# Moving the small FFN of three token chunks into the cross-attention loop of a one-core decoder layer

## The chip, the cores and the metric

The kernel runs on one core of one Trainium2 chip. The time is that of one execution in microseconds (us). Engines are named as in the profile: PE multiplies matrices and turns tiles (PEld is its weight load), ACT applies functions, DVE and POOL do vector work, and SP issues DMAs.

## The reference

The layer takes x (2048 tokens of 256 numbers) and a context (1601 rows of 192 numbers) and adds three branches to x, each on a normalised copy:

```
x = x + attn(layernorm(x))             # one head of 128, scores of cos and sin of angles
x = x + xattn(layernorm(x), ctx)       # 16 heads of 16, then relu(out @ W1 + b1) @ W2 + b2
x = x + moe(layernorm(x))              # 8 experts, each token to its best one
xattn: out = softmax(q k / 4) v ; h = relu(out @ W1 + b1) ; return h @ W2 + b2     # 256 -> 512 -> 256
moe:   logits = x @ Wr + br ; idx = argmax ; gate = softmax(logits)[idx]
       out = gate * (gelu(x @ W1[idx] + b1[idx]) @ W2[idx] + b2[idx])              # 256 -> 1024 -> 256
```

"The FFN" below is the 256 to 512 to 256 network at the end of `xattn`; the experts of `moe` are another thing.

## The kernel before, in words

The tokens stand in 16 tiles of 128, four tiles to a chunk, so there are chunks 0 to 3 (`NQ` = 4, `TPC` = 4). All matrix work is in float32 or in split 16-bit parts. Each engine has its own program, and semaphores order them. There are three stages.

**Lead-in.** Normalisation, the projections, and the first two chunks of self-attention.

**The cross loop.** 208 steps, `for k in range(STEPS + 2)`: step k is one tile of 128 context rows (13 of them, `MT`), one group of four heads (4, `NG`) and one chunk (4), the context tile fastest. In a step PE makes scores in two halves (L749, `c_scores`), ACT takes the exponential of each half, 128x1024 (L1101, `exp_cross`), and PE multiplies the exponentials of two steps before by the values (L763, `c_values`). The scores go through three pairs of PSUM banks: half i waits for the exponential of half i - 3. After each 13 steps DVE copies the accumulated bank (L1406) and PE turns it (a `ct` job, L692), DVE divides by the row sums (L1318 to L1325) and signals `c_xo`. Between the two halves of a step PE may run one **side job**, a piece of the self-attention of chunks 2 and 3: `ss`, `sv`, `den`, `wo`, `turn`, `q`. `work_order` writes out by hand which job stands at which step. The jobs share one PSUM bank, so each waits until the one before it was read (`side_read`). The last job before the change is at step 135; from 136 on a step holds at most a `ct`. ACT and DVE walk the same list and take their part of a job in its order. At the end of a chunk's self-attention a norm chain (L1204 to L1230) runs on DVE.

**The final stage.** DVE makes a flag that says whether an exponential went out of range, PE spreads it (L782), and every engine branches on it; the branch holds a slow general path that is not entered with these inputs. Then, chunk by chunk (`f_turn`, `f_up`, `f_down`, `f_turn3`, `f_logits`, `f_rank`): PE turns the chunk's attention output (L818), multiplies by W1 (L828), ACT applies relu (L1146), PE multiplies by W2 (L837), DVE adds to the residual (L1499) and runs the norm chain, PE turns the result (L849), makes the router's logits (L862), DVE chooses an expert (`choose`, L1446 to L1463), PE counts ranks with two matmuls (L872, L873), and DVE places the tokens (`place`, L1472 to L1483). `rsqrt_norm` signals `xn3_ok`, upon which SP stores the chunk's normalised rows and residual rows to DRAM (`x_rows`, L439 and L440). Once all four chunks are placed, DVE works out the blocks of the experts (from L1515), PE makes a table (L898), POOL gathers rows by it (L524), and 21 blocks of 128 tokens go through the experts (L913, L924, L934), POOL scattering the results (L529).

SP loads the experts' weights in its own order: the first half of W1 (`w1(0)`, 4 MB, L410) once the last `sv` job is made, the second half (`w1(1)`) when the cross loop has ended, then seven parts of W2 (`w2`, 1 MB each, L431), then the row stores of the chunks, then the last part of W2 (its place holds the FFN's own W2 until the FFN has ended) and the output biases (L451).

```
L769      for k in range(STEPS + 2):           # PE's loop; ACT and DVE walk the same steps
              c_scores(k, 0); c_values(k - 2); side jobs of step k; c_scores(k, 1)
```

Of the kernel before, what the change touches and what calls it, by code (L numbers as in the profile page):

```python
# [7 lines left out]
F32 = mybir.dt.float32  # L8
# [60 lines left out]
LEAD_UNITS = 2  # L69
VALUES_AT = ((0, 2), (2, 7), (7, MT))  # L70


def work_order():
# [59 lines left out]
def layer(nc, a, out):  # L133
    ctx = ExitStack()
    with ctx:
# [11 lines left out]

        x_rows = nc.dram_tensor("x_rows", [T, 2 * D], F32, kind="Internal").ap()
# [40 lines left out]
        lmean = sb("lmean", [P, TPC * E])[:, :].rearrange("p (t e) -> p t e", e=E)  # L189
# [22 lines left out]
        v_s = w1e[:, 8192:10240].rearrange("p (t n) -> p t n", t=NT)  # L212
        wo_s = w1e[:, 10240:10496]
# [30 lines left out]
        xn3T = vbuf[:, 2048:3072].rearrange("p (k n) -> p k n", k=KD)  # L244
# [11 lines left out]
        lg = vbuf[:, RV + 392:RV + 424].rearrange("p (t e) -> p t e", e=E)  # L256
        tile_i, bl_i = vbuf[:, RV + 424:RV + 440], vbuf[:, RV + 440:RV + 464]
        cum = [vbuf[:, RV + 464 + 12 * i:RV + 476 + 12 * i] for i in range(2)]
        nb, pad_row, own_row, lmax = vbuf[:, RV + 488:RV + 496], vbuf[:, RV + 496:RV + 497], vbuf[:, RV + 497:RV + 498], vbuf[:, RV + 500:RV + 504]
# [13 lines left out]
        top = sb("top", [P, TPC])  # L273
# [39 lines left out]
        b2_added = sem("b2_added")  # L313
# [17 lines left out]
        SIDE, O_CROSS, O_SELF = (4, 5, 7), 6, 7  # L331
        key_banks, value_banks = (4, 5, 6, 4, 5, 6, 4, 5), (6, 4, 5)
# [26 lines left out]
        def _(sp):  # L359
# [52 lines left out]

            sp.wait_ge(*made(("sv", NQ - 1, S_PAIRS - 1)))
# [3 lines left out]
            with sp.If(sp.value_load(again[0:1, 0:1], min_val=0, max_val=P) > 0):  # L417
# [6 lines left out]
                sp.wait_ge(m_pv, NT * NH)  # L424

            sp.wait_ge(c_mm, 2 * STEPS)
            sp.wait_ge(c_xo, NQ * NG)
            w1(1)
# [5 lines left out]
            def tokens(q):  # L434

                rows_v = x_rows.rearrange("(t p) n -> p t n", p=P)
                tiles = slice(q * TPC, (q + 1) * TPC)
                sp.wait_ge(xn3_ok, q + 1)
                sp.dma_start(rows_v[:, tiles, 0:D], xn[:, tiles, :]).then_inc(row_st[q], 16)  # L439
                sp.dma_start(rows_v[:, tiles, D:2 * D], res[:, tiles, :]).then_inc(row_st[q], 16)  # L440
# [15 lines left out]
        def _(pool):  # L456
# [79 lines left out]

            for q in range(NQ):
                pool.wait_ge(row_st[q], 32)
# [25 lines left out]
        def _(pe):  # L564
# [94 lines left out]

            def side(item):  # L660
# [24 lines left out]
                elif kind == "q":  # L685
                    for k in range(KD):
                        pe.wait_ge(*read(("turn", s, k)))
                        mm = pe.matmul(bank(b), wq_x[:, k, part * P:part * P + P], xT[0][:, k, :], start=(k == 0), stop=(k == KD - 1))  # L688
                elif kind == "ct":
# [94 lines left out]
            with pe.If(pe.value_load(again[0:1, 0:1], min_val=0, max_val=P) > 0):  # L784
# [20 lines left out]
                pe.wait_ge(m_out, NT * NH + 1)  # L805


            def f_turn(q):
                if q == 0:
                    pe.wait_ge(c_exp, 2 * MT * NQ * NG)  # L810
                    pe.wait_ge(c_xo, NQ * NG)
                for k in range(KD):
                    if q >= 2:
                        pe.wait_ge(r_xT, 2 * (q - 2) + 2)
                    elif q:
                        pe.wait_ge(f_xT, k + 1)
                    for t in range(TPC):
                        mm = pe.transpose(bank(k)[:, t * P:t * P + P], xo[:, q * TPC + t, k * P:k * P + P], ident[:, :])  # L818
                    mm.then_inc(f_tr, 1)

            def f_up(q):
                pe.wait_ge(f_xT, 2 * q + 2)
                for f in range(NF1):
                    i = NF1 * q + f
                    if i >= 3:
                        pe.wait_ge(f_relu, i - 2)
# [824 lines left out]
```

## Time and profile before

| | |
|---|---|
| runs of the kernel (3) | 885.07 us median, 884.9 to 886.07 |
| the profiled execution | 884.32 us, of which the span is 882.6 us |
| PE, ACT, DVE busy | 810.4, 560.9, 313.6 us |
| mean granted TensorE clock | 0.969 |
| cross loop without side jobs other than `ct` (steps 141 to 206) | 480.5 to 598.8 us |
| final stage before the blocks of the experts | 609.7 to 703.0 us |
| blocks of the experts | from about 709 us to the end |

The span is what the profiler saw; the execution's time is 1.7 us more. In rows of a timeline, "x8" merges eight instructions of one kind; a bracket gives the idle time of the engine before them and what ended it. A float32 product shows as several matmul records (a 128x128 by 128x512 product as two).

### The profile page before, as it was taken

How to read it: one execution, taken by the hardware profiler on the slowest of the kernel's cores; microseconds unless marked ns; L12 is line 12 of the kernel's file. 1: busy time of each engine (PE TensorE's matmuls, PEld its weight loads, DVE VectorE, ACT ScalarE, POOL GpSimd, SP SyncE). 2: the span in 40 equal slices, each digit the busy share in tenths (PEclk: the TensorE clock that was granted, in tenths of full speed). 3: DMA queues.
4: the chain of work that ended last, by engine and by line, in shares of the span. 5: the costliest groups of instructions: out<-in, count | busy, mean ns of one | idle time of the engine just before them, and what ended most of it. 6: DMA issues, size and time to landing. Idle time of an engine off the chain costs nothing.

```text
span 882.6 us, 13203 instructions
## 1 busy us (share of the span) xinstructions
PE 810.4 (92%) x4848; PEld 384.6 (44%) x4849; DVE 313.6 (36%) x821; ACT 560.9 (64%) x817; POOL 116.5 (13%) x91
## 2 busy tenths in 40 slices
PE   4999998999999999999999999997999369999995
PEld 2555543222222222222222111112577369999995
DVE  6936775331212342212342000001347643333332
ACT  1888323789899888898899999994322123333332
POOL 0233910000000000000030000000000023333332
PEclk9999999999999999999999999997999679999998
DMA  9000126750000001300004500003941411111110
GB/s 267 6 0 1 75 38 101 181 96 1 1 1 1 1 1 43 55 1 1 1 1 87 200 1 1 1 1 123 360 137 49 143 48 54 44 53 51 52 49 21
DMA packets 33223, 51.83 MB, mean 59 GB/s; under 512 B 3213, under 2 KB 25873, under 8 KB 33041
## 3 DMA queue, kind: packets, MB, share of 16 engines
q1 hardware_dynamic: 28624, 39.10, 16.7%
q0 software_dynamic: 3408, 11.41, 4.0%
q8 instruction: 34, 0.56, 0.3%
q10 hardware_dynamic: 1136, 0.60, 0.3%
q14 instruction: 21, 0.16, 0.1%
HBM read 37.33 MB, written 14.42 MB: 59 GB/s over the span
## 4 chain that ended last, share of the span: by engine, by line
PE 68%; ACT 14%; issue 9%; DVE 6%; POOL 1%; DMA 0%; ACTq 0%; DVEq 0%; POOLq 0%
PE psum L763 13%; ACT arena L1101 11%; PE psum L924 9%; PE psum L934 8%; PE psum L631 8%; PE psum L749 8%; PE psum L657 5%; PE psum L828 3%; PE psum L837 3%; PE psum L688 2%; DVE arena L1349 1%; PE psum L590 1%; PE psum L623 1%; PE psum L680 1%; PE psum L862 1%
## 5 line engine op out<-in xcount | busy, mean ns | idle before, releaser
L1101 ACT ACTIVATE arena<-psum 128x1024 f32<-128x1024 f32 (+1 forms) x416 | 387.3, 1119 | 29.8 <-PE psum L749 29.7
L763 PE MATMUL psum<-arena,vbuf 128*17 128x512 f32 (+1 forms) x1664 | 219.4, 599 | 2.1 <-ACT arena L1101 1.1
L749 PE MATMUL psum<-w1e,arena 64*128 64x512 f16 (+1 forms) x832 | 139.8, 387 | 10.1 <-DMA w1e<-q_parts 2.4
L1173 ACT ACTIVATE pbuf<-psum,duo 128x128 f32<-128x128 f32 x176 | 47.8, 382 | 103.1 <-PE psum L924 103.1
L749 PEld LDWEIGHTS psum<-w1e,arena 64*128 64x128 f16 (+1 forms) x832 | 32.8, 95 | 178.2 <-ACT arena L1101 138.1
L631 PE MATMUL psum<-w1e 128*128 128x512 f16 (+1 forms) x384 | 90.9, 380 | 2.4 <-DVE duo L1322 1.3
L924 PEld LDWEIGHTS psum<-vbuf,duo 128*128 128x128 f32 x704 | 83.7, 196 | 1.0
L924 PE MATMUL psum<-vbuf,duo 128*128 128x128 f32 x704 | 83.9, 279 | 0.0
L934 PE MATMUL psum<-arena,pbuf 128*128 x336 | 76.0, 380 | 0.0
L1406 DVE COPY w1e<-psum 128x512 f32<-128x512 f32 x16 | 11.1, 692 | 177.9 <-PE psum L763 177.9
L934 PEld LDWEIGHTS psum<-arena,pbuf 128*128 128x128 f32 x336 | 62.3, 191 | 7.5
L631 PEld LDWEIGHTS psum<-w1e 128*128 128x128 f16 (+1 forms) x384 | 34.7, 98 | 67.8 <-issue 25.8
L657 PE MATMUL psum<-pbuf,w1e 128*128 128x512 f32 x128 | 61.8, 606 | 0.0
L763 PEld LDWEIGHTS psum<-arena,vbuf 128*17 128x17 f32 (+1 forms) x1664 | 27.9, 95 | 72.0 <-issue 66.1
L1036 ACT ACTIVATE pbuf<-psum 128x512 f32<-128x512 f32 x48 | 28.7, 597 | 40.0 <-PE psum L631 39.6
L1300 DVE TENSOR_TENSOR arena<-arena,pbuf 128x1024 f32<-128x1024 f32 x24 | 31.8, 1326 | 53.1 <-ACT pbuf L1036 43.4
L511 POOL TENSOR_TENSOR res<-res,rows 128x4096 f32<-128x4096 f32 x1 | 9.0, 8980 | 296.4 <-DVE duo L1230 296.4
L529 POOL DMA_INDIRECT out<-res,duo x21 | 34.7, 1653 | 98.9 <-DVE res L1576 75.5
L524 POOL DMA_INDIRECT res<-x_rows,duo x23 | 24.1, 1048 | 101.8 <-DVE duo L1546 92.3
L657 PEld LDWEIGHTS psum<-pbuf,w1e 128*128 128x128 f32 x128 | 23.1, 190 | 31.2 <-issue 27.2
L1583 DVE TENSOR_TENSOR res<-psum,res 128x256 f32<-128x256 f32 x21 | 8.9, 425 | 77.3 <-PE psum L934 77.3
L1556 DVE COPY duo<-w1e 128x2048 f32 x23 | 28.5, 1238 | 18.6 <-issue 17.3
(218 smaller groups left out, 720.6 us busy)
## 6 DMA issues: line engine op xcount, KB each, us to landing
w1e<-in_w SPq DMA_DIRECT2D x2, 4096.0 KB, 15.5
arena<-in_w SPq DMA_DIRECT2D x8, 1024.0 KB, 12.7
w1e<-q_parts SPq DMA_DIRECT2D x32, 128.0 KB, 5.1
arena<-k_parts SPq DMA_DIRECT2D x32, 100.1 KB, 9.4
res<-in_x SPq DMA_DIRECT2D x4, 512.0 KB, 12.7
q_parts<-duo SPq DMA_DIRECT2D x8, 256.0 KB, 2.3
q_whole<-duo SPq DMA_DIRECT2D x4, 512.0 KB, 7.2
x_rows<-pbuf SPq DMA_DIRECT2D x4, 512.0 KB, 3.4
```

Of the source, the lines that this page charges most:

```text
L529: pool.indirect_dma_start(out=out_rows, out_offset=bass.IndirectOffsetOnAxis(ap=token_out[:, b:b + 1], axis=0), in_=ys[j], in_offset=None, ...
L631: mm = pe.matmul(bank(b), k_[1][:, c, kt * P:kt * P + P], q_[0][:, c, s * QC:s * QC + QC], start=(n_ == 0), stop=(n_ == len(PASSES) - 1))
L657: mm = pe.matmul(bank(b), v_s[:, kt, :], pbuf[:, i % 4, h * QC:h * QC + QC], start=(kt == first), stop=(kt == last))
L749: mm = pe.matmul(bank(2 * (i % 3) + e, QC, n), kst[half, HP * g + hf, t * P:t * P + n], qst[c % 2][half, HP * g + hf, :], start=True, stop ...
L763: mm = pe.matmul(psum[32 * h:32 * h + VW, O_CROSS, :], vx[0:n, t, hh * VW:(hh + 1) * VW], p_x[(2 * k + h // 2) % 6][0:n, (h % 2) * QC:(h % ...
L924: mm = pe.matmul(psum[:, 2 * j + f // 4, (f % 4) * P:(f % 4) * P + P], w1s[j][:, k, f * P:f * P + P], xgT[j][:, k, :], start=(k == 0), sto ...
L934: mm = pe.matmul(bank(down_bank[j], D), hT[j][:, f, :], arena[:, ds(e * (NF * D) + f * D, D)], start=(f == 0), stop=(f == NF - 1))
L1036: ins = act.activation(pbuf[:, i % 4, h * QC:h * QC + QC], from_pe, ACT.Exp, scale=1.0 / math.sqrt(HD))
L1101: act.activation(p_x[i % 6][0:n, :], psum[0:n, 2 * (i % 3):2 * (i % 3) + 2, :].rearrange("p b n -> p (b n)"), ACT.Exp, scale=SCORE).then_i ...
L1173: ins = act.activation(hT[j][:, f, :], psum[:, 2 * j + f // 4, (f % 4) * P:(f % 4) * P + P], ACT.Gelu, bias=b1b[j][:, f:f + 1])
L1300: dve.tensor_tensor(acc, acc, pbuf[:, i % 4, :], ALU.add).then_inc(s_acc, 1)
L1556: dve.tensor_copy(w1s[j], w1v[:, :, ds(e * F, F)]).then_inc(g_w, 1)
```

## The change

The FFN of chunks 0, 1 and 2 becomes 30 side jobs at steps 141 to 206. Per chunk there are two `ft` (turn, four transposes), four `fu` (two products of 512 columns, and relu on ACT) and four `fd` (four products of 256 columns, and the add on DVE); the last `fd` of a chunk is followed by its norm chain on DVE. They stand at steps 141 to 160, 164 to 186 and 188 to 206, one in about two steps, the last one at step 206. Because the residual is now changed before the flag is known, SP first stores the whole residual (2 MB) to DRAM, and the general path restores it and does the FFN again. In the final stage only chunk 3 goes through the FFN; the routing of chunks 0 to 2 is done in one go (12 tiles at once, with a scan in four steps for the running counts), and chunk 3's afterwards. The row stores of chunks 0 to 2 go ahead of `w1(1)`; those of chunk 3 are issued by POOL.

```diff
@@ work_order
+    for q, (first, last) in enumerate(((141, 161), (164, 187), (188, 207))):
+        free = [k for k in range(first, last) if not steps[k]]
+        items = ffn_items(q)              # 2 ft, 4 fu, 4 fd
+        for n, item in enumerate(items):
+            steps[free[-1 if n == len(items) - 1 else n * len(free) // len(items)]].append(item)
@@ SP
+            sp.wait_ge(b2_added, 1)
+            sp.dma_start(res_keep.rearrange("(t p) n -> p t n", p=P), res[:, :, :]).then_inc(res_kept, 16)
             sp.wait_ge(*made(("sv", NQ - 1, S_PAIRS - 1)))
             w1(0)
...
             sp.wait_ge(c_xo, NQ * NG)
-            w1(1)
...
+            for q in range(AHEAD):
                 tiles = slice(q * TPC, (q + 1) * TPC)
                 sp.wait_ge(xn3_ok, q + 1)
                 sp.dma_start(rows_v[:, tiles, 0:D], xn[:, tiles, :]).then_inc(row_st[q], 16)
                 sp.dma_start(rows_v[:, tiles, D:2 * D], res[:, tiles, :]).then_inc(row_st[q], 16)
+            sp.wait_ge(*made(("fd", AHEAD - 1, TPC - 1)))
+            w1(1)
...
             for e in range(E - 1):
                 w2(e)
-            for q in range(NQ - 1):
-                tokens(q)
-            tokens(NQ - 1)
-            sp.wait_ge(f_y, 2 * NQ)
+            sp.wait_ge(f_y, 2)
             w2(E - 1)
@@ POOL
+            pool.wait_ge(xn3_ok, NQ)
+            rows_v, tiles = x_rows.rearrange("(t p) n -> p t n", p=P), slice(AHEAD * TPC, NT)
+            pool.dma_start(rows_v[:, tiles, 0:D], xn[:, tiles, :]).then_inc(row_st[AHEAD], 16)
+            pool.dma_start(rows_v[:, tiles, D:2 * D], res[:, tiles, :]).then_inc(row_st[AHEAD], 16)
@@ PE, side jobs
+                if kind == "ft":
+                    for t in range(TPC):
+                        mm = pe.transpose(psum[:, b, t * P:t * P + P], xo[:, q * TPC + t, part * P:part * P + P], ident[:, :])
+                elif kind == "fu":
+                    for c in range(KD):
+                        mm = pe.matmul(bank(b), w1_x[:, c, part * P:part * P + P], xT[0][:, c, :], start=(c == 0), stop=(c == KD - 1))
+                else:
+                    for f in range(NF1):
+                        mm = pe.matmul(bank(b, D), h_f[:, f, part * P:part * P + P], w2_x[:, f, :], start=(f == 0), stop=(f == NF1 - 1))
@@ PE, final stage
-            f_turn(0)
-            for q in range(NQ):
...
+            f_turn()
+            f_turn3(0)
+            f_up()
+            f_turn3(1)
+            f_logits(0)
+            f_turn3(2)
+            f_logits(1)
+            f_logits(2)
+            f_down(0)
+            f_rank(0)
+            f_down(1)
+            f_turn3(AHEAD)
+            f_logits(AHEAD)
+            f_rank(1)
@@ ACT, side jobs
+                if kind == "ft":
+                    return act.copy(xT[0][:, part, :], from_pe)
+                return act.activation(h_f[:, part, :], from_pe, ACT.Relu, bias=cols[:, XB1 + part:XB1 + part + 1])
@@ DVE, side jobs
+                elif kind == "fd":
+                    dve.wait_ge(*made(item))
+                    if s == 0 and part == 0:
+                        dve.wait_ge(b2_added, 1)
+                        dve.wait_ge(res_kept, 16)
+                    tile = res[:, s * TPC + part, :]
+                    dve.tensor_tensor(tile, tile, psum[:, side_bank(item), 0:D], ALU.add).then_inc(side_read[spot[item][0]], 1)
+                    if part == TPC - 1:
+                        dve.wait_ge(*read(item))
+                        chunk_norm(s, xn3_ok)
@@ DVE, final stage; choose and place take a group of tiles, (0, 12) or (12, 16)
+                if g:
+                    for t in range(n):
+                        ch.link(dve.tensor_tensor(base[:, t0 + t + 1, :], base[:, t0 + t, :], in_bank(1)[:, t, :], ALU.add))
+                else:
+                    ch.link(dve.tensor_copy(scan[:, 8:20, :], in_bank(1)))
+                    for i, back in enumerate((1, 2, 4, 8)):
+                        src, dst = scan[:, 20 * (i % 2):20 * (i % 2) + 20, :], scan[:, 20 * (1 - i % 2) + 8:20 * (1 - i % 2) + 20, :]
+                        ch.link(dve.tensor_tensor(base[:, 1:n + 1, :] if back == 8 else dst, src[:, 8:20, :], src[:, 8 - back:20 - back, :], ALU.add))
...
+            choose(0)
+            place(0)
...
+            add(0)
+            chunk_norm(AHEAD, xn3_ok, lambda: add(1))
+            choose(1)
+            place(1)
```

## Rows read from the trace of the kernel before

**Rows 1.** Windows: busy us of each engine, granted clock, DMA share, GB/s.

```profile
480.50:598.80 118.30, 111.91 (x804) 23.13 (x800) 9.42 (x25) 118.30 (x131) 0.00 (x0) 1.00 0.14 45
300.00:330.00 30.00, 30.00 (x194) 8.05 (x194) 12.91 (x40) 26.47 (x30) 0.00 (x0) 1.00 0.00 1
```

**Rows 2.** Timeline, the last steps of the cross loop: start us, us.

```profile
597.00 0.91 PE L749 MATMUL psum<-w1e,arena 64*128 64x512 f16 x4
...
598.82 0.92 PE L749 MATMUL psum<-w1e,arena 64*128 64x512 f16 x4
...
604.09 0.69 DVE L1406 COPY w1e<-psum 128x512 f32<-128x512 f32 x1 [17.88 <-PE psum L763]
```

**Rows 3.** Chain of waits, 300 to 330 us: start us, us, what.

```profile
300.53 0.98 PE psum L763 x8
301.51 0.54 PE psum L749 x4
...
312.44 0.59 PE psum L692 x4
```

**Rows 4.** Timeline, side jobs `q` of chunk 3.

```profile
464.74 1.99 PE L688 MATMUL psum<-duo,w1e 128*128 128x512 f32 x4
...
466.65 0.61 PE L749 MATMUL psum<-w1e,arena 64*128 64x512 f16 x4
...
470.20 0.78 ACT L1043 ACTIVATE duo<-psum,qbias,qscale 128x512 f32<-128x512 f32 x1 [0.83 <-PE psum L688]
```

**Rows 5.** Chain of waits, the final stage.

```profile
609.74 1.96 PE psum L818 x8
...
612.36 9.05 PE psum L828 x16
...
648.59 6.97 PE psum L828 x16
655.56 0.87 PE psum L849 x8
656.43 7.08 PE psum L837 x32
...
664.38 1.69 PE psum L862 x16
```

**Rows 6.** Timeline of DVE: norm chain, add, `choose`, `place`, blocks.

```profile
448.83 0.42 DVE L1208 BATCH_NORM_STATS2 stats<-res 128x6 f32<-128x256 f32 x1
...
453.48 1.38 DVE L1230 TENSOR_SCALAR duo<-res,mv,rstd 128x256 f32<-128x256 f32 x4
...
682.48 0.69 DVE L1499 TENSOR_TENSOR res<-res,psum 128x512 f32<-128x512 f32 x1 [0.31 <-PE psum L837]
...
697.06 0.19 DVE L1453 TENSOR_TENSOR vbuf<-psum,lmean 128x32 f32<-128x32 f32 x1 [1.61 <-PE psum L862]
...
700.15 0.75 DVE L1472 TENSOR_TENSOR vbuf<-vbuf,psum 128x8 f32<-128x8 f32 x4 [1.22 <-PE psum L873]
...
702.41 0.69 DVE L1483 TENSOR_TENSOR pbuf<-lane,rank 128x512 bf16<-128x512 f32 x1
703.02 0.16 DVE L1515 TENSOR_SCALAR vbuf<-vbuf 128x8 f32<-128x8 f32 x1
...
704.24 0.29 DVE L1524 TENSOR_TENSOR vbuf<-vbuf 128x128 f32<-128x128 f32 x1
```

**Rows 7.** Windows of the final stage; columns as in the first group.

```profile
612.00:616.00 4.00, 3.64 (x5) 1.58 (x6) 0.00 (x0) 0.31 (x1) 0.00 (x0) 0.50 1.03 398
...
632.00:636.00 4.00, 4.00 (x11) 1.81 (x10) 3.10 (x15) 1.37 (x2) 0.00 (x0) 1.00 1.10 348
...
654.00:656.00 2.00, 2.00 (x10) 1.12 (x9) 0.23 (x2) 0.97 (x2) 0.00 (x0) 1.00 0.91 308
```

**Rows 8.** Timeline, the first gather and the first turn after it.

```profile
709.21 1.08 POOL L524 DMA_INDIRECT res<-x_rows,duo  x1 [92.31 <-DVE duo L1546]
...
712.75 0.66 PE L913 MATMUL psum<-ident,res 128*128 128x128 f32 x2 [5.08 <-DMA res<-x_rows,duo]
```

More of the change, by code:

```diff
@@ L688, in side @@
                         mm = pe.matmul(bank(b), wq_x[:, k, part * P:part * P + P], xT[0][:, k, :], start=(k == 0), stop=(k == KD - 1))
+                elif kind == "ft":
+                    pe.wait_ge(c_xo, NG * (s + 1))
+                    mm = ffn(item, b)
+                elif kind == "fu":
+                    for c in range(KD):
+                        pe.wait_ge(*read(("ft", s, c)))
+                    mm = ffn(item, b)
+                elif kind == "fd":
+                    for f in range(NF1):
+                        pe.wait_ge(*read(("fu", s, f)))
+                    mm = ffn(item, b)
                 elif kind == "ct":
@@ L823, in f_up @@
                 for f in range(NF1):
-                    i = NF1 * q + f
-                    if i >= 3:
-                        pe.wait_ge(f_relu, i - 2)
-                    for k in range(KD):
-                        mm = pe.matmul(bank(2 + i % 3), w1_x[:, k, f * P:f * P + P], xT[q % 2][:, k, :], start=(k == 0), stop=(k == KD - 1))
-                    mm.then_inc(f_h, 1)
-            def f_down(q):
-                pe.wait_ge(f_relu, NF1 * (q + 1))
-                for t in range(TPC):
-                    if q and t % 2 == 0:
-                        pe.wait_ge(f_res, 2 * (q - 1) + t // 2 + 1)
+                    if f >= 3:
+                        pe.wait_ge(f_relu, f - 2)
@@ L836, in f_down @@
+                    for c in range(KD):
+                        mm = pe.matmul(bank(2 + f % 3), w1_x[:, c, f * P:f * P + P], xT[1][:, c, :], start=(c == 0), stop=(c == KD - 1))
+                    mm.then_inc(f_h, 1)
+            def f_down(h):
+                if h == 0:
+                    pe.wait_ge(f_relu, NF1)
+                    pe.wait_ge(r_xT, 2 * AHEAD)
+                for t in (2 * h, 2 * h + 1):
                     for f in range(NF1):
-                        mm = pe.matmul(psum[:, 6 + t // 2, (t % 2) * D:(t % 2) * D + D], h_x[:, f, t * P:t * P + P], w2_x[:, f, :],
+                        mm = pe.matmul(psum[:, 6 + h, (t % 2) * D:(t % 2) * D + D], h_x[:, f, t * P:t * P + P], w2_x[:, f, :],
@@ L1025, in first_exp, with ffn @@
                                ACT.Exp, scale=1.0 / math.sqrt(HD)).then_inc(s_exp, 1)
+            def ffn(item, from_pe):
+                kind, q, part = item
+                if kind == "ft":
+                    return act.copy(xT[0][:, part, :], from_pe)
+                return act.activation(h_f[:, part, :], from_pe, ACT.Relu, bias=cols[:, XB1 + part:XB1 + part + 1])
             def side(item):
                 kind, s, part = item
[L1029 removed]
+                if kind not in ("ss", "turn", "q", "ft", "fu"):
                     return
@@ new lines, in _ @@
+                redo = Chain(dve, redo_own)
+                for n, (kind, q, part) in enumerate(item for q in range(AHEAD) for item in ffn_items(q)):
+                    if kind == "fd":
+                        dve.wait_ge(redo_made, n + 1)
+                        tile = res[:, q * TPC + part, :]
+                        dve.tensor_tensor(tile, tile, psum[:, O_SELF, 0:D], ALU.add).then_inc(redo_read, 1)
+                        if part == TPC - 1:
+                            dve.wait_ge(redo_read, n + 1)
+                            chunk_norm(q, redo_done, None, redo)
```

276 lines of the change are left out of this document (134 added, 142 removed).

## The prediction

> **What bounds the kernel now.** I read the windows first. From step 141 to step 206 of the cross loop (480.5 to 598.8 us) ACT is busy 118.30 of 118.30 us and PE 111.91, of which part only looks busy; in the stretch from 300 to 330 us, where side jobs stand at about every second step, PE is busy 30.00 of 30.00 and ACT 26.47 [rows 1]. So the loop has two limits: with side jobs PE is the bound, without them ACT is, and PE has room. How much: a bare step lasts 1.82 us there (scores of one step at 597.00, of the next at 598.82) [rows 2], while in the PE-bound stretch the chain of waits gives a step 0.98 us of values and 0.54 us of scores, 1.52 us in all [rows 3]. The room is 0.30 us a step, 20 us over 66 steps.
>
> The chain of waits of the final stage is PE's almost throughout: per chunk 0.87 us (turn), 6.97 (up), 0.87 (turn of the result), 7.08 (down), and 1.69 for the logits of the chunk before [rows 5]. The first chunk's turn and up take 1.96 and 9.05 us, because the granted clock is 0.50 there, 1.2 GHz; it is 1.00 later [rows 5, 7]. The stage lasts from 609.74 to 703.02 us, 93.3 us [rows 5, 6].
>
> **The sum, part by part.** Times are against the profiled execution (884.32 us, span 882.6), which is 0.75 us under the median of 885.07.
>
> *1. The FFN in the loop: +32.4 us.* The count goes from the side position of step 141 (480.5) to that of step 206 (598.8), 65 steps. PE's work there: 65 x 1.52 = 98.8; five `ct` jobs at 0.59 [rows 3] = 3.0; six `ft`, four transposes each like a `ct`, 3.5; twelve `fu`, two products of 512 columns like a `q` job, whose successor on PE starts 1.91 us after it (464.74 to 466.65) [rows 4] = 22.9; eleven `fd` (the twelfth follows in part 2). An `fd` is eight matmul records of L837; 32 take 7.08, so eight take 1.77, and a job carries about 0.16 us of change-over (a `q` job has four records of L828's kind, 6.97 / 4 = 1.74, and takes 1.91): 1.93 each, 21.2 us. Sum 149.4. At its head ACT is behind with a full queue of scores and the short `ft` jobs don't pay for that, about 1 us idle: 150.4. Taken from it 118.3: +32.1; with the roundings 32.4. ACT does not bind: 130 exponentials at 0.91 (half a bare step) are 118.3, and 18 copies and relus at no more than 0.78 [rows 4] are 14, in all 132 < 150. Bounds: all change-overs hidden (0.17 x 12 + 0.16 x 11) and no idle at the head gives +27.8; the bare steps between the jobs still at ACT's pace gives the second rival. DVE gets twelve adds and three norm chains. A chain takes 6.0 us (448.83 to 453.48 + 1.38) [rows 6]; those of chunks 0 and 1 start at steps 160 and 186 and the next DVE copy for PE is due at 170 and 196, ten steps later: hidden. If that cover were gone, PE would wait for the copied bank.
>
> *2. The last job: +3.3 us.* The last `fd` stands at step 206 and its norm chain is ahead of the last bank copy on DVE. Before, the copy starts 5.3 us after the side position of step 206 (604.09 - 598.8) [rows 2]. After: `fd` 1.93, add 0.1 + 0.46, chain 6.03, so 8.55 us. PE's own last values would be there at about 6.3 (the job, then three exponentials at 0.92 and 1.1 us of values), so DVE ends last, and PE, ACT, SP and the flag all stand behind that copy: +3.3.
>
> *3. The final stage: -51.6 us.* Counted from its first turn. Two turns at low clock (1.96 + 1.75) to 3.7; `f_up` half-fast until the clock rises, as before some 6.5 us after PE resumed, then 0.43 a record: to 12.0. Then at full clock two turns (0.87) and three logits (1.69): to 18.9. The choice for 12 tiles begins on DVE: nine operations, 0.22 us apart for 32 columns (697.06 on), 0.33 for 128 (L1524, 0.29) [rows 6], so about 0.30 for 96: to 21.5, beside `f_down(0)` (3.54, to 22.4). Ranks 0.5: 23.0. `place(0)`: copy, four scan steps, four wide operations at 0.30, four narrow at 0.20, and the comparison with 1536 columns, which I put at 1.8 (three times 0.69 is the bound): 5.0, to 28.0. There `add(0)` starts; `f_down(1)` ended at 26.5, so here DVE is the bound. Then as before: two adds of 0.74 and the chain of 6.03: 35.5. The router's logits of chunk 3 no longer wait for `place`: they start when turned, at about 31.6, and end by 34 even at low clock, where before they came after the chain. `choose` 1.92 + 0.25, ranks 1.17 at low clock, `place` 2.87 (700.15 to 703.02) [rows 6]: 41.7. Before 93.3. Of the 51.6 us, 45 is PE's FFN of three chunks (3 x 14.9), the rest the logits off the path and the routing in one go.
>
> *4. DMA: +1.0 us.* Ahead of the experts' blocks must be landed: 3.1 MB of row stores, 4.2 of `w1(1)`, 8.4 of W2, 1.0 of chunk 3's rows. Stores run at 308 GB/s with the engines 91% busy, so 338 full; `w1` at 398, `w2` at 348 [rows 7]. 9.4 + 10.5 + 24 + 3.1 = 47.0, from about 1.6 after the stage's start: 48.6, and near 50 with the receipt. PE needs the weights for its first gathered block, before at 712.75, which is 9.7 after 703.02 [rows 6, 8]; after, 41.7 + 9.7 = 51.4. So the loads are hidden by 1 to 3 us only. The first gather is issued at 709.21, 6.2 after [rows 8], now 47.9, and shares the engines with the tail of the loads: I charge 1.0, with bounds 0 and 6. The store of the residual (2.1 MB, 6 us) and `w1(0)` behind it fall at 480 to 500 us, where the window shows a DMA share of 0.14 [rows 1]; the first `fd` is due at about 507: nothing, and if the store were late by more than 15 us, PE would wait at the second `fd`.
>
> The stores of chunk 3's rows move from SP, where they would stand behind the W2 loads, to POOL. They start at 35.5 and must be landed before the gather at 47.9. If POOL's queue gets half of the engines beside SP's, 1 MB takes about 6 us, so 42; if it were served after SP's backlog, 49, and the gather would be a further 1 us late. The Trainium skill (DMA: Bandwidth & Descriptors, Queues, rings and completion order) says that an engine serves its queues in turn, packet by packet: by that it is 42 and the sum stays. Against the change speaks another rule of the Trainium skill (SBUF, Who interferes with whom): descriptors that POOL writes are held up while DVE is in a two-port mode. By it the stores would lose what DVE's short copies take, under 2 us, and 42 becomes 44, still hidden; no row here shows such a hold-up.
>
> Sum: 32.4 + 3.3 - 51.6 + 1.0 = -14.9. 884.32 - 14.9 = 869.4 for a profiled execution, **870.0** beside the median.
>
> **The rivals.** *Loads end last* (0.15). For: 15.7 MB now have to land in 51 us, the margin is 1 to 3 us, and stores may run below 308. Against: the three rates come from this very stage with the engines full [rows 7]. At 10% less, the end is at 55 and the gathers wait 4 more: 874.
>
> *The jobs don't fill ACT's gaps* (0.11). After each job ACT has run dry and PE then meets it at ACT's pace, so the 31 steps without any job stay at 1.82: +9.3, 879. Against: the 300 to 330 window, where PE is never idle with the same mixture.
>
> *Cheaper* (0.08): change-overs and head hidden, 865.
>
> *Slower: the clock stays low in the final stage* (0.04). PE pauses 3.3 us longer before it (part 2), and it restarts with transposes. Before, the granted clock is 0.50 at 612 to 616 and full at 632 [rows 7]. If it stayed at 0.50 until the ranks, the 16.2 us of PE work from 6.7 to 22.9 would double, `f_down(1)` (7.1 then) would outlast `place(0)` by 2.1, and the last turn would take 0.6 more: 18.9, and 870 becomes 889; it decides from about 13 us of such work on. Against: PE is never idle from the first turn on, as before, when the same start of the stage got its clock back during the first up (9.05 us, 6.97 for the third) [rows 5].
>
> *It doesn't do what it says* (0.02): the flag chooses the general path, or an `fd` waits for the store of the residual. The flag is a function of the inputs, and these don't change; 885 or more.
>
> **Numbers.** The forecast has 0.60. Range 864.5 to 878: its low end is the cheap case, its high end the loads at their bound of 6 (875) and nearly the ACT case. 0.2% of 885 is 1.8 us, about what a measurement can tell. Faster by more 0.93, within it 0.03, slower 0.04.
>
> **What would show it.** Right: PE 99% busy in the loop from 480 us on, L763's steps 1.52 apart where no job stands; the last L1406 copy at about 640 (604.1 + 35.7) and behind a norm chain; the stage's first turn at 645, L1515 at 687; and from there the same blocks. Wrong: ACT-bound steps between jobs; PE's first gathered block waiting for an L431 load, over 10 us after L1515; a granted clock of 0.50 past 655 us; or a long wait of DVE before the first `fd`.

## The result and the profile after

The changed kernel takes 876.96 us (median of 5 runs, 876.23 to 880.72) where the kernel before takes 884.9 beside it; the ratio is 0.9924, with a 95% interval of 0.9898 to 0.9949. It is faster, by 7.9 us between the medians and by 6.8 between the means; the interval spans 4.5 to 9 us. The forecast was 870.0, 15 us faster, with a range of 864.5 to 878: the sign and the range are right, the size is about half.

The profiled execution took 876.23 us. The head of its page:

```profile
span 874.4 us, 13162 instructions
## 1 busy us (share of the span) xinstructions
PE 802.5 (92%) x4815; PEld 378.3 (43%) x4841; DVE 308.0 (35%) x786; ACT 563.1 (64%) x817; POOL 117.6 (13%) x93
```

Its loop in the views of [rows 1]: PE is now busy in all but 2.7 of 153.7 us, ACT has gaps.

```profile
480.00:633.68 153.68, 151.02 (x960) 46.33 (x960) 24.98 (x92) 131.11 (x149) 0.00 (x0) 1.00 0.15 49
```

The timeline, from the first `ft` (the side position of step 141) over the last `fd` (that of step 206) to the last bank copy, the last `ct`, the flag's product, the first turn of the final stage, its first down product, the wide comparison of `place(0)` and the first step of DVE's block computation; columns are start us, us, engine, line, what it does, and idle time before it with its releaser:

```profile
479.93 0.66 PE L683 MATMUL psum<-ident,duo 128*128 128x128 f32 x4
...
633.68 1.13 PE L689 MATMUL psum<-arena,w1e 128*128 128x256 f32 x4
...
642.12 0.68 DVE L1468 COPY w1e<-psum 128x512 f32<-128x512 f32 x1
...
642.95 1.08 PE L735 MATMUL psum<-ident,w1e 128*128 128x128 f32 x4 [2.96 <-DVE w1e L1468]
...
646.05 0.59 PE L825 MATMUL psum<-small,ones 128*128 128x1 f32 x2 [2.01 <-DVE small L1478]
...
651.77 1.94 PE L861 MATMUL psum<-ident,duo 128*128 128x128 f32 x8 [5.14 <-issue]
...
669.68 5.39 PE L879 MATMUL psum<-arena,vbuf 128*128 128x256 f32 x16
...
678.75 1.76 DVE L1561 TENSOR_TENSOR pbuf<-lane,rank 128x1536 bf16<-128x1536 f32 x1
...
694.12 0.16 DVE L1584 TENSOR_SCALAR vbuf<-vbuf 128x8 f32<-128x8 f32 x1
```

Between these landmarks the span can be split without a rest. Those of before are 480.5, 598.8, 604.09, 609.74 and 703.02 [rows 1, 2, 5, 6].

| stretch | before | after | difference | forecast |
|---|---|---|---|---|
| to the side position of step 141 | 480.5 | 479.93 | -0.6 | 0 |
| to that of step 206 | 118.3 | 153.75 | +35.4 | +32.4 |
| to the last bank copy | 5.29 | 8.44 | +3.2 | +3.3 |
| to the first turn | 5.65 | 9.65 | **+4.0** | 0 |
| final stage, to L1584 (L1515 before) | 93.28 | 42.35 | -50.9 | -51.6 |
| to the end of the span | 179.6 | 180.3 | +0.7 | +1.0 |
| sum | | | -8.2 | -14.9 |

So 4.0 of the missing 6.7 us lie in a stretch for which the prediction had no term at all, and 3.0 in the loop. What the 4.0 is made of can be read above: from the flag's product to the first turn it is 5.72 us, where the kernel before needed 2.17 (607.57 to 609.74), so 3.55. "issue" says that nothing visible released the turn. The remaining 0.45 is the last `ct`, 1.08 us for 0.63. PE now stands 2.96 us before it in place of 0.91, and the granted clock, 1.00 from 640 to 642 us, is 0.50 from 643 on. The `ct` before the change:

```profile
604.93 0.63 PE L692 MATMUL psum<-ident,w1e 128*128 128x128 f32 x4 [0.91 <-DVE w1e L1406]
```

The windows of the final stage, columns as in [rows 1]. The first shows the clock coming back from 0.50, about 4.7 us after the first turn began:

```profile
656.00:657.00 1.00, 1.00 (x3) 0.53 (x2) 0.00 (x0) 0.04 (x1) 0.00 (x0) 0.77 1.02 352
...
664.00:668.00 4.00, 4.00 (x38) 4.00 (x38) 0.00 (x0) 1.62 (x4) 0.00 (x0) 1.00 1.03 417
668.00:672.00 4.00, 4.00 (x24) 3.53 (x24) 1.88 (x8) 0.00 (x0) 0.00 (x0) 0.76 1.06 364
672.00:676.00 4.00, 4.00 (x19) 3.47 (x18) 0.72 (x4) 0.00 (x0) 0.00 (x0) 0.81 1.10 348
676.00:680.00 4.00, 2.96 (x14) 2.28 (x12) 3.62 (x12) 0.00 (x0) 0.00 (x0) 1.00 1.10 348
```

The granted clock falls to 0.76 and 0.81 although PE is busy 4.00 of 4.00 us before and during it. What PE did before it fell, from 662.70 us on: a set of turns, logits (16 records of 8 columns), a set of turns, and two more sets of logits. The first down product then took 5.39 us where 3.65 follows later at full clock.

### The profile page after: what moved, and what is told of

It reads as the page before. It is cut to its first block and busy times, and to the rows that moved or that the text cites. A ratio compares the mean times of both kernels' runs of the same rounds, so it can differ in the third digit from the quotient of the medians.

```text
span 874.4 us, 13162 instructions
## 1 busy us (share of the span) xinstructions
PE 802.5 (92%) x4815; PEld 378.3 (43%) x4841; DVE 308.0 (35%) x786; ACT 563.1 (64%) x817; POOL 117.6 (13%) x93
## 5 line engine op out<-in xcount | busy, mean ns | idle before, releaser
L1155 ACT ACTIVATE arena<-psum 128x1024 f32<-128x1024 f32 (+1 forms) x416 | 391.8, 1040 | 44.3 <-PE psum L792 44.2
L792 PE MATMUL psum<-w1e,arena 64*128 64x512 f16 (+1 forms) x832 | 130.7, 384 | 4.6 <-ACT arena L1155 2.0
L792 PEld LDWEIGHTS psum<-w1e,arena 64*128 64x128 f16 (+1 forms) x832 | 29.5, 95 | 147.8 <-ACT arena L1155 95.2
L806 PEld LDWEIGHTS psum<-arena,vbuf 128*17 128x17 f32 (+1 forms) x1664 | 27.8, 95 | 80.3 <-issue 73.5
L1427 DVE TENSOR_TENSOR res<-res,psum 128x256 f32<-128x256 f32 x12 | 5.1, 422 | 67.7 <-PE psum L689 67.7
```

The lines of the kernel that those rows point to most:

```text
L792: mm = pe.matmul(bank(2 * (i % 3) + e, QC, n), kst[half, HP * g + hf, t * P:t * P + n], qst[c % 2][half, HP * g + hf, :], start=True, stop ...
L806: mm = pe.matmul(psum[32 * h:32 * h + VW, O_CROSS, :], vx[0:n, t, hh * VW:(hh + 1) * VW], p_x[(2 * k + h // 2) % 6][0:n, (h % 2) * QC:(h % ...
L1155: act.activation(p_x[i % 6][0:n, :], psum[0:n, 2 * (i % 3):2 * (i % 3) + 2, :].rearrange("p b n -> p (b n)"), ACT.Exp, scale=SCORE).then_i ...
```

## Experiments

Each median stands beside runs of the kernel before on the same chip (medians of 884.2 to 885.2 us), and the ratio is to those. "Gap" is from the flag's product to the first turn, "stage" from there to the first step of the block computation, "down" the first down product; all three are from the profiled execution of each.

| run | edit to the changed kernel | us, median (lowest to highest) | ratio to before [95%] | gap | down | stage |
|---|---|---|---|---|---|---|
| changed kernel | | 876.96 (876.23-880.72) | 0.9924 [0.9898, 0.9949] | 5.72 | 5.39 | 42.35 |
| e1_late_rows | row stores after the first turn | 879.76 (876.28-881.01) | 0.9930 [0.9912, 0.9947] | 5.88 | 6.10 | 45.81 |
| e2_no_redo | general path without the redone FFN | 877.08 (876.41-877.41) | 0.9911 [0.9896, 0.9925] | 2.21 | 6.04 | 45.73 |
| e3_early_last | last jobs 3 steps earlier | 874.33 (873.69-875.84) | 0.9878 [0.9864, 0.9893] | 6.13 | 6.59 | 43.12 |
| e4_ft_dve | `ft` copies on DVE | 881.20 (879.01-881.63) | 0.9952 [0.9938, 0.9965] | 5.23 | 6.50 | 46.24 |
| e5_interleave | logits between up products | 875.03 (873.34-875.90) | 0.9894 [0.9875, 0.9912] | 6.21 | 3.70 | 40.74 |
| e6_pe_loop | PE's redo as a loop | 872.96 (872.23-877.20) | 0.9880 [0.9857, 0.9903] | 2.23 | 6.06 | 45.76 |
| e7_all | e3, e5 and e6 | 870.55 (870.41-872.58) | 0.9846 [0.9832, 0.9859] | 2.25 | 3.70 | 40.01 |
| e9_rows_loop | e7, and row stores of two chunks in the loop | **868.42** (868.11-868.98) | 0.9814 [0.9799, 0.9828] | 2.24 | 3.70 | 41.40 |
| e11_plain_3 | e2 (no redo), and 96 unexecuted matmuls | 879.23, one run | | 5.32 | 6.05 | 45.77 |
| e12_plain_1 | e2 (no redo), and 32 unexecuted matmuls | 873.61, one run | | 2.24 | 5.39 | 42.40 |
| | *edit to the kernel before* | | | | | |
| kernel before | | 884.32 profiled | | 2.17 | | 93.28 |
| e8_before_long | 96 unexecuted matmuls | 887.65 (886.18-889.22) | 1.0036 [1.0023, 1.0049] | 2.32 | | 96.59 |
| e10_before_6 | 192 unexecuted matmuls | 888.06, one run | | 5.53 | | 93.37 |

### What is in the gap before the final stage

Two theories. The row stores of chunks 0 to 2 are new in this stretch, and they fill the DMA engines while PE waits. Or it is PE's own path: the general path, which the flag skips, now also holds the FFN of three chunks, and PE jumps over it.

`e1_late_rows`:

```
             rows_v = x_rows.rearrange("(t p) n -> p t n", p=P)
+            sp.wait_ge(f_tr, 1)
             for q in range(AHEAD):
```

> The changed kernel, with SP's row stores of chunks 0 to 2 held until PE's first turn of the final stage is made. In the changed kernel PE stands 5.1 us between the flag's matmul (L825, 646.05) and that turn (651.77); before the change it was 1.6. Theory A (the row stores, which SP starts 1.3 us after the flag, hold up PE's next instructions): the gap falls to about 1.6 and the execution to about 876.2 - 3.5 = 872.7. Theory B (the longer general path that PE jumps over does it): the gap stays near 5.1 and the time within 1 of 876.2. Either way the weights' loads begin up to 5 us later and still end before the first gathered block.

The gap stayed, with no store on the engines: 5.88 us. The median was to stay within 1 us of 876.2 by this theory and is 879.76; the profile has the difference in the stage, 45.81 us for 42.35, for which see the section on the clock.

```profile
647.09 0.59 PE L826 MATMUL psum<-small,ones 128*128 128x1 f32 x2 [2.01 <-DVE small L1479]
...
652.97 1.30 PE L862 MATMUL psum<-ident,duo 128*128 128x128 f32 x5 [5.30 <-issue]
```

`e2_no_redo` takes the redone FFN out of the general path on all engines, with the reload of the residual. That leaves out work of the general path only, which these inputs don't enter.

```
-                for n, item in enumerate(item for q in range(AHEAD) for item in ffn_items(q)):
-                    ...
-                    ffn(item, O_SELF).then_inc(redo_made, 1)
-                pe.wait_ge(redo_done, AHEAD)
```

> The changed kernel with the second run of the FFN taken out of the general path of all engines (it leaves out the restoring of the residual and the 30 jobs there; that path is not entered with these inputs). Theory B (PE's jump over a longer path): the gap before the first turn falls from 5.1 to about 1.6, time about 872.7. Theory A (row stores): gap stays 5.1, time within 1 of 876.2.

The gap is 2.21 us, as before the change.

```profile
647.00 0.59 PE L822 MATMUL psum<-small,ones 128*128 128x1 f32 x2 [2.01 <-DVE small L1466]
...
649.21 1.94 PE L853 MATMUL psum<-ident,duo 128*128 128x128 f32 x8 [1.62 <-issue]
```

The median did not follow (877.08): what the gap gave came back in the stage, 45.73 for 42.35, for which see below. `e6_pe_loop` keeps the redo whole but writes it on PE as a loop over the chunks, whose queries DVE copies to one fixed place:

```
-                for n, item in enumerate(item for q in range(AHEAD) for item in ffn_items(q)):
-                    if n:
-                        pe.wait_ge(redo_read, n)
-                    ffn(item, O_SELF).then_inc(redo_made, 1)
+                with pe.Fori(0, AHEAD) as q:
+                    for n, (kind, _, part) in enumerate(ffn_items(0)):
+                        pe.wait_ge(redo_read, q * 11 + n + 1)
+                        ...
+                        mm.then_inc(redo_made, 1)
```

> The changed kernel with PE's 30 jobs of the general path written as a loop over the three chunks, so that PE jumps over about a third of them (the others' parts stay). Theory B: the gap between the flag's matmul and PE's first turn falls from 5.7 to 2.2 or at least to 3.5. If the length is not it but the mere presence of a part behind the general path's last wait: 5 or more.

The gap is 2.23 us and the median 872.96, 4 us better, though the two ratios' intervals overlap a little: two of the five runs took 877.0 and 877.2 us, and the profile is of one of these. So it is PE's path alone, and not the waits of the other engines. Is it the amount of code? The reverse test puts 96 matmuls, those of three chunks' FFN without waits, at the end of the general path of the kernel *before*:

```
                 pe.wait_ge(m_out, NT * NH + 1)
+                for q in range(NQ - 1):
+                    ...
+                            pe.matmul(bank(7), w1_x[:, c, f * P:f * P + P], xT[0][:, c, :], ...)
```

> The kernel before, with only PE's matmuls of such a repeated FFN added at the end of its general path, which is not entered: nothing that runs is changed. Theory B: the gap between the flag's matmul and the first turn grows from 2.2 to about 5.7, time 885 + 3.5 less what the clock gives back. Rival (the gap needs the changed kernel's other traffic or instructions): gap 2.2, time unchanged.

At first sight this speaks against it: the gap is 2.32 us. But the kernel is 3.5 us slower than the one before beside it (887.65 against 884.17), and the timeline of PE shows where:

```profile
608.84 0.58 PE L782 MATMUL psum<-small,ones 128*128 128x1 f32 x2 [2.01 <-DVE small L1426]
611.16 0.45 PE L828 MATMUL psum<-ident,duo 128*128 128x128 f32 x1 [1.73 <-issue]
614.61 1.65 PE L828 MATMUL psum<-ident,duo 128*128 128x128 f32 x7 [3.01 <-issue]
```

PE executes one product behind the jump and then stands for 3.01 us, again with nothing that releases it. The stall is the same and lies one record later; it is in the 96.59 us of the stage, 3.3 more than before. Three more kernels have twice the code in the kernel before, and plain matmuls in place of the redo in the changed one:

> The kernel before with 192 unexecuted matmuls at the end of PE's general path, twice as many as in the run that had 96 and kept the gap between the flag's matmul and the first turn at 2.3 us. Theory 'PE's jump costs by the amount of code that it skips, with a threshold': the gap becomes about 5.7, as in the changed kernel. Rival 'amount is not it, something else in the changed kernel is': 2.2 to 2.4 again.

> The changed kernel without the redo on any engine (which had a gap of 2.2), and 96 unexecuted matmuls with no waits or increments in its place on PE. Theory 'amount of code': 5.7 us here. Rival 'it was the waits and increments between the matmuls (some 60 instructions or events more), or where the code lies': 2.2 to 2.4, as in the kernel before with the same 96.

> As the run before it, with 32 unexecuted matmuls in place of 96. By the theory of the amount of code 2.2, since the loop form, which has about as many, had 2.2; a gap of 5.7 here would mean that it is where the code after the jump lies, not how much is skipped.

The gaps are 5.53, 5.32 and 2.24 us. e10's first turn:

```profile
613.44 1.94 PE L828 MATMUL psum<-ident,duo 128*128 128x128 f32 x8 [4.94 <-issue]
```

So code without any wait in it is enough, 32 matmuls more cost nothing, 96 or 192 cost 3.0 to 3.4 us, and twice as much doesn't cost twice: the price is for one event. Which event it is, the DMA view shows. It has queues of kind "instruction". In the changed kernel, from 648.5 to 649.0 us, inside the gap:

```profile
q8 instruction: 1, 0.02, 18.5%
```

In e8 a packet of the same queue and size lands between 612.0 and 612.5, inside the 3.01 us:

```profile
q8 instruction: 1, 0.02, 13.1%
```

In e10 (610.5 to 611.0) and e11 (648.5 to 649.0) it also lands inside the stall, and so it does in e1, e3, e4 and e5. Where there is no stall it comes after the first turn has begun (e12 at 649.5 with the turn at 649.02, e2, e6, e7, e9), and in the kernel before q8 has none from the flag to 620 us. A second queue of this kind, q14, doesn't go with the stall: e6 and e7 have a packet of it in this stretch without the stall, and e11 has the stall without one. The profile doesn't say which engine a queue belongs to. The reading that fits all fourteen kernels is that the code behind the jump is loaded when PE needs it. The Trainium skill (Runtime: NRT & Kernel Launch, Instruction fetch mechanics) says so: code is brought in pages, in order, and a taken branch whose target is not in the pages at hand waits for a fetch by DMA. The traces agree in that an instruction packet lands inside each stall; its price here is 3.0 to 4.0 us. That the stall can lie a product behind the jump (e8) fits a target near the end of a page that is at hand; the runs don't show page boundaries, so this stays an inference. Nor do they tell how much is skipped from where the code behind the jump lies: each edit changes both.

### The clock in the final stage

The three sets of logits stand next to each other in the new order. `e5_interleave` puts up products between them:

```
-            f_up()
+            f_up((0, 1))
             f_turn3(1)
             f_logits(0)
+            f_up((2,))
             f_turn3(2)
             f_logits(1)
+            f_up((3,))
             f_logits(2)
```

> The changed kernel with the logits of chunks 0, 1 and 2 (16 matmul records of 8 columns each) spread between the up products of chunk 3 in place of standing in a row after them; the work is the same. Seen so far: with the clock granted in full, PE's pieces from the first turn to L1515's successor take 42 us, but the stage was 42.4 to 46.2 us, since the granted clock falls to 0.50 while PE works without a pause on logits and turns, and stays there for the down products after them (5.4 to 6.0 us for what takes 3.5). Theory C (a run of narrow products counts as little work for the clock): the granted clock stays at 1.00 from the first up to the end of the down products, the stage takes 40 to 42 us in its profile, and the median is 2 to 3 below the changed kernel's 876.96. Rival D (the fall comes at its own time, whatever PE does): dips of the same length remain, stage 42 to 46, median as the changed kernel's.

The clock stays full through the same stretch, and the down product takes 3.70 us:

```profile
664.00:668.00 4.00, 4.00 (x29) 3.23 (x28) 0.00 (x0) 1.65 (x3) 0.00 (x0) 1.00 1.03 419
668.00:672.00 4.00, 4.00 (x26) 3.37 (x25) 1.16 (x5) 0.69 (x1) 0.00 (x0) 1.00 1.05 374
672.00:676.00 4.00, 4.00 (x23) 3.56 (x22) 2.24 (x10) 0.00 (x0) 0.00 (x0) 1.00 1.10 348
```

In e2, whose order is that of the changed kernel, it stayed low longer. By windows of one us it is under 1.00 from 664 to 675 us; in the changed kernel's profile it is so from 670 to 674.

```profile
664.00:668.00 4.00, 4.00 (x23) 4.00 (x22) 0.00 (x0) 0.58 (x2) 0.00 (x0) 0.55 1.01 414
668.00:672.00 4.00, 4.00 (x15) 3.64 (x15) 1.71 (x7) 0.00 (x0) 0.00 (x0) 0.50 1.04 385
672.00:676.00 4.00, 4.00 (x15) 3.28 (x15) 0.51 (x2) 0.00 (x0) 0.00 (x0) 0.67 1.10 349
```

The kernel before had such a fall already, and the prediction, which took the clock for full after the first up product, passed it over. Behind turns, one set of logits and the two rank products of 32 columns (L872, L873, up to 677.05) the clock is 0.50 from 678 to 681 us, with PE busy throughout from 675 on:

```profile
676.00:677.00 1.00, 1.00 (x11) 1.00 (x10) 0.00 (x0) 0.00 (x0) 0.00 (x0) 1.00 0.00 0
...
678.00:679.00 1.00, 1.00 (x4) 0.82 (x3) 0.86 (x6) 0.00 (x0) 0.00 (x0) 0.50 0.00 0
```

So a fall can follow a single set; after the two sets before it (646.74 and 664.22) the clock stayed full, as in e5.

Over all profiles of the changed kernel and its variants the two orders don't overlap: with the logits in one block the down product takes 5.39 to 6.59 us (8 kernels) and the stage 42.35 to 46.24; spread out it takes 3.70 in all three, and the stage 40.01 to 41.40. What is shown is that the order decides it here; which products weigh how much, no run separates. The clock's return at the head of the stage varies too, from 2.9 us after the first turn began (e3) to 6.0 (e9), which is why e3 has the longest down product and yet a stage of 43.12. The low stretches vary from run to run of one kernel: e6 took 872.2 to 873.0 us with a mean granted clock of 0.969 to 0.971, and 877.0 and 877.2 us with 0.965; the changed kernel 876.2 to 877.0 with 0.967 to 0.969, and 879.0 and 880.7 with 0.963. So two profiles of block-order kernels can differ by 3 to 4 us in this stage for no reason of their own. That hid e2's gain of 3.5 us: e12 executes what e2 executes, with the same gap, and its one run has a stage of 42.40 for 45.73 and took 873.61 us for 877.08.

### The loop

The loop is 3.0 us longer than the sum. PE's pieces are as assumed; what is added is idle time. A pair of `ft` jobs is followed by scores before ACT is ready (the third line below waits 0.47, and the two products of scores start 0.86 us apart, elsewhere 0.2), and where a step without a job follows a bank copy or a full ACT queue, the values wait:

```profile
483.17 1.05 PE L806 MATMUL psum<-arena,vbuf 128*17 128x512 f32 x8
484.16 0.39 PE L792 MATMUL psum<-w1e,arena 64*128 64x512 f16 x2
485.02 0.39 PE L792 MATMUL psum<-w1e,arena 64*128 64x512 f16 x2 [0.47 <-ACT arena L1155]
...
520.21 0.61 PE L792 MATMUL psum<-w1e,arena 64*128 64x512 f16 x4
521.18 1.05 PE L806 MATMUL psum<-arena,vbuf 128*17 128x512 f32 x8 [0.37 <-ACT arena L1155]
...
609.68 0.63 PE L792 MATMUL psum<-w1e,arena 64*128 64x512 f16 x4
610.65 1.05 PE L806 MATMUL psum<-arena,vbuf 128*17 128x512 f32 x8 [0.34 <-DVE w1e L1468]
```

`e4_ft_dve` moves the copies of the `ft` jobs from ACT to DVE, to take them out of ACT's queue:

```
-                if kind not in ("ss", "turn", "q", "ft", "fu"):
+                if kind not in ("ss", "turn", "q", "fu"):
...
+                elif kind == "ft":
+                    ...
+                    dve.tensor_copy(xT[0][:, part, :], psum[:, side_bank(item), :]).then_inc(side_read[spot[item][0]], 1)
```

> The copies after the six ft jobs on DVE in place of ACT. In the changed kernel the steps around them have PE waiting 0.5 us each for ACT (two scores 0.74 us apart where 0.22 is usual), 2 to 3 us of the 3.9 us that the loop takes beyond the sum of PE's pieces. Theory (ACT, still behind with exponentials there, cannot take a copy too): those waits shrink to 0.1 to 0.2 and the loop is 2 us shorter: 874. Rival (the waits are the queue of scores running dry whichever engine copies): no change over 0.5 us.

The loop took 153.71 us, the same. The scores no longer wait for ACT (0.3 us of idle before L792 in the whole loop, for 1.7), but now the `ft` products wait 2.0 us for DVE. The wait moved. The median is 4 us *worse* (the two ratios' intervals overlap slightly); of this the profile shows the stage, 46.24 us, with the clock at 0.50 to 0.64 from 668 to 680 us. Whether DVE's copies bring that on or chance does, the runs don't tell.

`e3_early_last` ends the last range of jobs at step 204:

```
-    for q, (first, last) in enumerate(((141, 161), (164, 187), (188, 207))):
+    for q, (first, last) in enumerate(((141, 161), (164, 187), (188, 204))):
```

> The jobs of chunk 2 at steps 188 to 203 in place of 188 to 206. Theory (the last norm chain stands on DVE ahead of the last bank copy): chain over before the copy, so the copy starts about 5.3 us after the side position of step 206 in place of 8.4: time about 3 less, 873. Rival (PE is the bound to the end, the jobs only crowd, and their waits grow): less than 1 gained.

From the first `ft` to the last bank copy it is 160.94 us (481.38 to 642.32) where it was 162.19. So 1.25 us of the 3.2 come back and not all, because the bare steps at the end run at ACT's pace: the copy no longer waits for the norm chain, but 3.31 us for PE's last values. PE's pause before the last `ct` is 0.91 us again and the `ct` takes 0.63, another 0.45. The median is 2.6 us better, for 3 expected, and the two ratios' intervals don't overlap; what it gains beyond these 1.7 the landmarks don't explain.

### All together, and what then binds

> The last jobs at steps 188 to 203, the interleaved logits and PE's looped general path together. If theories B and C hold: -1.4 (last copy) -3.5 (gap) -2 (clock) against 876.2 to 877: 869 to 871. If C falls, 872 to 874.

The median is 870.55 us. But the first gathered block waits longer than in any kernel so far:

```profile
695.28 1.07 POOL L539 DMA_INDIRECT res<-x_rows,duo  x1 [10.56 <-DVE duo L1626]
...
701.45 0.66 PE L960 MATMUL psum<-ident,res 128*128 128x128 f32 x2 [7.70 <-DMA res<-x_rows,duo]
```

From the gather's issue to PE's turn it is 6.17 us, in the kernel before 3.54 [rows 8], in the changed one 3.52 (700.29 to 703.81). SP issues the last load, that of the output biases, at 692.09; the loads still fill the engines. e12, whose first gather is issued at 697.60, has 4.37 us, and the kernels that issue it at 699.39 or later have 3.44 to 3.62. With the stage at 40 us, the prediction's rival "loads end last" comes true; it put the price at 4 us, and here it is 2.6. `e9_rows_loop` takes 2.1 MB out of it:

```
             w1(0)
+            rows_v = x_rows.rearrange("(t p) n -> p t n", p=P)
+            for q in range(AHEAD - 1):
+                tiles = slice(q * TPC, (q + 1) * TPC)
+                sp.wait_ge(xn3_ok, q + 1)
+                sp.dma_start(rows_v[:, tiles, 0:D], xn[:, tiles, :]).then_inc(row_st[q], 16)
+                sp.dma_start(rows_v[:, tiles, D:2 * D], res[:, tiles, :]).then_inc(row_st[q], 16)
             sp.wait_ge(flag_ok, 1)
...
-            for q in range(AHEAD):
+            for q in (AHEAD - 1,):
```

and stores them again in the general path.

> All three edits of e7, and SP stores the rows of chunks 0 and 1 during the loop, as each chunk is normed, instead of after the last bank copy (the general path stores them again). In e7 PE's first gathered block began 7.7 us after the router's end later than its gather allowed: the first gather took 6.2 us where 3.5 is usual, because the loads still filled the engines. Theory 'the DMA engines bind e7': 2.1 MB, about 6 us, leave the final stage, the first gather lands in about 3.5 us, the first gathered block starts 2 to 3 us sooner after the last DVE step, and the median goes from 870.6 to about 868. Rival 'the first gather is late for another reason (its own descriptors on POOL)': unchanged, 870 to 871. Rival 'stores in the loop delay w1(0) or the loop': the loop gets longer than 150.4, no gain.

```profile
693.67 1.07 POOL L549 DMA_INDIRECT res<-x_rows,duo  x1 [10.56 <-DVE duo L1636]
...
697.12 0.66 PE L970 MATMUL psum<-ident,res 128*128 128x128 f32 x2 [4.97 <-DMA res<-x_rows,duo]
```

The gather takes 3.45 us again, the loop is no longer for the stores in it (160.95 us from the first `ft` to the last bank copy, as in e3), and the median is 868.42 us: 8.5 us better than the change as it was made, and the narrowest spread of all (0.9 us). It is the best kernel of this study.

## Why the prediction was half right

*What bounds the kernel.* Right. PE has room in the steps without jobs and is full once they are filled; the work of three chunks costs 35 us there and cost 45 in the final stage.

*1, the loop: +35.4 for +32.4.* The count of work holds to 0.1 us a piece: `ft` 0.59, `fu` 1.92, `fd` 1.93. Mis-sized is the term "about 1 us idle at the head": idle time occurs at each `ft` pair and at steps without a job, 4.2 us in all by the distances between the starts (149.6 us of work in 153.75). Two slips in the working are small: the 0.3 added "with the roundings" has no term, and the stated low bound of +27.8 comes to +27.3 by its own pieces. The rival that bare steps stay at ACT's pace (+9.3) is wrong; the values wait 0.4 us for ACT in the whole loop. DVE's norm chains and the store of the residual are hidden, as written: the first `fd` started at 506.82, the time at which it was due.

*2, the last job: +3.2 for +3.3.* Right, and the copy stands behind the norm chain, as said.

*From the copy to the first turn: +4.0 for nothing.* **This is the step that failed.** The sum went from "PE, ACT, SP and the flag all stand behind that copy: +3.3" straight to a final stage "counted from its first turn", and took the stretch between as unchanged. But the change adds 96 matmuls to the path that PE jumps over there. They are never executed, and the prediction costed none of the redo. They cost 3.5 us (e2 and e6 without, 3.1 in e11 with the matmuls alone). The other 0.45 is the last `ct` at the low clock, behind the longer pause that part 2 itself forecast. The 3.0 us of idle time in the loop is the second part of the miss.

*3, the final stage: -50.9 for -51.6.* The sum is right by two errors of opposite sign. `place(0)` was forecast well: it took 4.83 us (675.59 to 680.42) for 5.0, its wide comparison 1.76 for the 1.8 assumed. The clock was forecast to stay full once it had risen in the first up product, and fell; that is 1.7 us in the first down product of this profile and 2.4 to 2.9 in others (5.39, and 6.04 to 6.59, against 3.65). Against it stands that the clock rose 4.7 us after the first turn began and not 6.5, so the down product began at 17.9 us of the stage and not at 18.9. That the stage came within 0.7 us is luck: in the profiles of e1, e2, e4, e6 and e11 it is 45.7 to 46.2 us for the 41.7 forecast. Of the prediction's signs of being wrong one came true, a granted clock of 0.50 past 655 us. The rival "the clock stays low" had the wrong cause (a pause before the stage) but was right that the clock was not safe here; its defence, that PE is never idle, is what e2's and this kernel's windows refute, and the fall at 678 us of the kernel before. The Trainium skill (TensorE: Matmul & The Clock Gate, Part 1) ties the clock to how busy PE has been; here the profile has PE busy without pause while the clock falls, so the profile's busy share does not tell it, and the order of what PE executes does: e5 changes only the order.

*4, DMA: +0.7 for +1.0.* The loads were hidden, and nothing waited for them: from the first gather to PE's turn it is 3.52 us for 3.54, so the term itself is nothing. The 0.7 is the first expert product, 6.07 us for 5.42, and that the two numbers agree is luck. The stores of chunk 3's rows on POOL, issued at 688.20 and 688.98, took 6.8 and 7.7 us to landing beside SP's loads, so both were there by 696.7, ahead of the gather at 700.29. The estimate of 6 us at half of the engines was close in its sum and not in its make-up: no packet of POOL's queue moves before 692.5, and from 692 to 694 us it moves 0.41 MB beside 0.35 of SP's. Whether DVE's work held the stores up at first, as the prediction considered, no run separates. By the queue rule of the Trainium skill (DMA: Bandwidth & Descriptors, Queues, rings and completion order), that an engine serves its queues in turn, they should not wait for SP's backlog, and they didn't. e7 shows it best: POOL's queue (q0) moves all of its 1.05 MB by 692 us, most of it from 688 to 690 (the first two lines), while SP's (q1) still has loads for the whole of 694 to 696 (the last):

```profile
q0 software_dynamic: 169, 0.63, 79.0%
q1 hardware_dynamic: 173, 0.16, 23.8%
...
q1 hardware_dynamic: 683, 0.70, 110.7%
```

The margin of "1 to 3 us" was right too: once e3, e5 and e6 together put the first gather 5 us earlier (695.28 for 700.29), the loads bound, and e7 paid 2.6.

The chances (0.60 for the forecast) gave too little to places where the sum had no term at all; nearly every rival was about a term already in it.

## What to carry to other kernels

- Code that is never executed has a price where an engine jumps over it: 3 to 4 us of PE here, in one step and not by the matmul. A loop in the fallback path avoided it here. Look for "issue" before, or just after, the first instruction behind a branch.
- Don't put many narrow products in a row ahead of wide ones on the critical path; spread them between wide products of the same stage. Here the stage took 40.0 to 41.4 us in place of 42.4 to 46.2. By itself (e5) it lowered the median by 1.9 us, with overlapping intervals. Look in the profile before the change for such a fall: it was there, for 3 us.
- When a stage gets shorter, ask again what was hidden beside it by how much. A margin of 1 to 3 us in the prediction was the next bound after three small repairs.

## What the runs showed of the hardware that was not expected

- A stall of PE behind a jump, read above as a wait for its own code: 3.01 us after the first product behind the jump in one kernel, 3.0 to 4.0 more of gap ahead of it in the others (5.23 to 6.21 for 2.2), with an instruction packet of 0.02 MB landing inside it.
- The granted clock falls to 0.50 (1.2 GHz) with PE busy 4.00 of 4.00 us, after turns and products of 8 columns (e2, 668 to 672 us).
- Kernels with the same order of instructions in the final stage spend different times at the low clock there: 5.39 to 6.59 us for the same down product. One profile of each can misplace 3 us.
